# Asking for a part's scores one fill sooner, and inverting row sums ahead of a copy, in a masked attention layer

## The diff under test

In TensorE's step the two scores of part 2 (the third part) of unit v + 1 are asked for ahead of the first fill of part 1, not behind it. In VectorE's step the reciprocal of the row sums stands ahead of the copy of the weighted values, where it stood behind the first copy of a fill.

```diff
@@ block.tensor
                     score(v + 1, 1, 0)
                     score(v + 1, 1, 1)
                     turn(v, 0, 0, 1, 2, 3)
-                    turn(v, 1, 0)
                     score(v + 1, 2, 0)
                     score(v + 1, 2, 1)
-                    turn(v, 1, 1, 2, 3)
+                    turn(v, 1, 0, 1, 2, 3)
                     turn(v, 2, 0)
                     score(v + 1, 3, 0)
                     score(v + 1, 3, 1)
@@ block.vector
                     add_sums(v - 1)
+                    invert_sums(v - 1)
                     copy_ctx(v - 1)
                     mask_scores(v + 1, 1, 0)
                     mask_scores(v + 1, 1, 1)
                     copy(v, 0)
-                    invert_sums(v - 1)
                     mask_scores(v + 1, 2, 0)
                     mask_scores(v + 1, 2, 1)
```

## The program it belongs to

```python
mask = adj.astype(jnp.float32) + jnp.eye(n, dtype=jnp.float32)
q = (h @ Wq.T + bq).reshape(n, N_HEADS, D_K)
k = (h @ Wk.T + bk).reshape(n, N_HEADS, D_K)
v = (h @ Wv.T + bv).reshape(n, N_HEADS, D_K)
scores = jnp.einsum('nhd,mhd->hnm', q, k) / jnp.sqrt(jnp.float32(D_K))
scores = jnp.where(mask[None, :, :] == 0, jnp.float32(-1000000000.0), scores)
attn = jax.nn.softmax(scores, axis=-1)
ctx = jnp.einsum('hnm,mhd->nhd', attn, v).reshape(n, D_MODEL)
attn_out = ctx @ Wo.T + bo
h1 = _layer_norm(h + attn_out, ln1_g, ln1_b)
ff = jax.nn.relu(h1 @ W1.T + b1) @ W2.T + b2
h2 = _layer_norm(h1 + ff, ln2_g, ln2_b)
```

## The kernel as it stood

| what | before |
|---|---|
| time, median of 3 runs (lowest to highest) | 2282.34 us (2282.15 to 2283.8) |
| the profiled execution: its time, its span | 2282.16 us, 2280.3 us |
| PE busy | 2244.7 us (98%) |
| PEld busy | 1766.3 us (77%) |
| ACT busy | 1923.8 us (84%) |
| DVE busy | 1863.3 us (82%) |
| POOL busy | 1009.8 us (44%) |

### One profiled run, no edit

How to read it: one execution, slowest core, us unless ns; L and a number is a source line. 1 busy time by engine, 2 the same in 40 slices (tenths; PEclk the granted TensorE clock), 3 DMA queues, 4 the chain that set the end, 5 groups by cost and what they waited for, 6 DMA issues and landing times. The chain is left out here.

```text
span 2280.3 us, 50408 instructions
## 1 busy us (share of the span) xinstructions
PE 2244.7 (98%) x19968; PEld 1766.3 (77%) x19968; DVE 1863.3 (82%) x3776; ACT 1923.8 (84%) x2724; POOL 1009.8 (44%) x592
## 2 busy tenths in 40 slices
PE   8999999999999999999999999999999999899997
PEld 4688888888888888888888888888888888667665
DVE  4788888988888888888888988888898888645544
ACT  4499999999999999999999999999999999822221
POOL 6175555555555555555555555555555551000000
PEclk9999999999999999999999999999999999999999
DMA  9632222222222222276222222222222220301110
GB/s 310 225 116 83 86 83 85 78 83 82 80 86 84 82 82 87 78 181 171 87 87 87 87 87 87 87 84 88 82 80 84 82 82 27 98 21 53 56 38 19
DMA packets 152279, 208.80 MB, mean 92 GB/s; under 512 B 16880, under 2 KB 77296, under 8 KB 151280
## 3 DMA queue, kind: packets, MB, share of 16 engines
q1 hardware_dynamic: 151120, 201.39, 29.7%
q0 software_dynamic: 928, 4.19, 0.5%
HBM read 178.26 MB, written 23.07 MB: 88 GB/s over the span
## 5 line engine op out<-in xcount | busy, mean ns | idle before, releaser
L118 POOL TENSOR_SCALAR mask<-adj_part 128x512 bf16<-128x512 int32 x504 | 967.5, 1925 | 877.9 <-DMA adj_part<-in_adj 679.9
L784 DVE CUSTOM_DVE_ANT_0 exps<-score_ps,mask 128x1024 f32<-128x1024 f32 x1024 | 1220.8, 1220 | 39.9 <-PE score_ps L643 26.9
L757 ACT ACTIVATE exps<-exps,neg_max 128x2048 f32<-128x2048 f32 x512 | 1020.4, 1997 | 3.3 <-DVE neg_max L795 3.3
L679 PEld LDWEIGHTS turn_ps<-ident,exps 128*128 128x128 f32 x8192 | 917.5, 140 | 54.4 <-ACT exps L757 2.3
L679 PE MATMUL turn_ps<-ident,exps 128*128 128x128 f32 x8192 | 956.8, 272 | 2.8 <-ACT turned_sb L745 2.5
L745 ACT ACTIVATE turned_sb<-turn_ps 128x512 f32<-128x512 f32 x1536 | 830.8, 597 | 77.5 <-PE turn_ps L679 65.9
L643 PE MATMUL score_ps<-k_stack,q_stack 128*128 128x512 f32 x2048 | 611.1, 420 | 1.5 <-DVE part_max L784 1.5
L695 PE MATMUL turn_ps<-turned_sb,v_sb 128*32 128x256 f32 x8192 | 468.6, 381 | 0.0
L643 PEld LDWEIGHTS score_ps<-k_stack,q_stack 128*128 128x128 f32 x2048 | 336.7, 189 | 117.0 <-issue 53.4
L695 PEld LDWEIGHTS turn_ps<-turned_sb,v_sb 128*32 128x32 f32 x8192 | 253.1, 110 | 175.3 <-issue 21.1
L807 DVE COPY turned_sb<-turn_ps 128x512 f32<-128x512 f32 x512 | 351.2, 686 | 7.5 <-PE turn_ps L679 7.5
(11 more groups left out here) (57 smaller groups left out, 666.8 us busy)
## 6 DMA issues: line engine op xcount, KB each, us to landing
adj_part<-in_adj SPq DMA_DIRECT2D x496, 256.0 KB, 2.8
q_stack<-q_halves SPq DMA_DIRECT2D x256, 64.0 KB, 2.3
q_halves<-turned_sb SPq DMA_DIRECT2D x16, 512.0 KB, 4.7
k_stack<-k_halves SPq DMA_DIRECT2D x16, 512.0 KB, 8.5
exps<-in_x_T SPq DMA_DIRECT2D x8, 512.0 KB, 11.7
k_stack<-exps SPq DMA_DIRECT2D x32, 128.0 KB, 6.2
k_halves<-turned_sb SPq DMA_DIRECT2D x8, 512.0 KB, 5.3
ctx_rows<-ctx_rows_sb SPq DMA_DIRECT2D x64, 64.0 KB, 2.5
```

The costliest lines, as they stand in the source:

```text
L118: nc.gpsimd.tensor_scalar(mask[buf][:, c * CONV:(c + 1) * CONV], adj_part[c % 2][:, :], 0.0, MASKED, ALU.is_equal, ALU.mult).then_inc(adj_ ...
L679: last = nc.tensor.transpose(bank_of(v, FILLS * k + f)[:, j * P:(j + 1) * P], part[:, kt * P:(kt + 1) * P], ident[:, :])
L757: nc.scalar.activation(exps[s][:, cols], exps[s][:, cols], ACT.Exp, bias=neg_max[:, b, s:s + 1], scale=1.0, accum_out=half_sums[:, b, half ...
L784: nc.vector.tensor_tensor_reduce(out=exps[s][:, part_of(u, k)], in0=score_ps[s][:, :], in1=mask[u // GROUP % 2 * PAIRED + s][:, k * WIDE:( ...
```

## Timing with the edit

Slower: a run takes 4.2% more time than it did.

| what | before | after |
|---|---|---|
| time, median | 2282.24 us (2281.97 to 2283.8, 4 runs) | 2378.67 us (2377.15 to 2381.5, 4 runs) |
| ratio, 95% interval | 1 | 1.0422 (1.0404 to 1.0441) |
| the profiled execution: its time, its span | 2282.16, 2280.3 us | 2378.86, 2377.0 us |
| PE busy | 2244.7 us (98%) | 2270.3 us (96%) |
| PEld busy | 1766.3 us (77%) | 1757.2 us (74%) |

The change costs 96.4 us. The work is the same (50408 instructions in both, ScalarE's busy time within 0.1 us) and so is the granted clock, so the time has gone into waiting.

What follows compares the result with a forecast made beforehand. The loop between TensorE and ScalarE (copy, last exponential, copy that frees a bank) was taken to bound the step. A loss of 0.8 us in each of 127 steps, 102 us, gave 2384 us, 8 in 10 between 2352 and 2402.

Steps and rivals of the forecast that it cites:

- The place of the wait: TensorE's 28 transposes reusing the bank of part 1's fill 1: restart near 1010.85 to 1010.9 instead of 1010.05.
- The delay of the fill: Part 1's fill 0, behind four score matmuls (about 1.0 us) and VectorE's maximum (0.06): ScalarE's copy starts 1.06 us later.
- The spare time: ScalarE's copy of part 1's fill 1, before TensorE reuses its bank: some 0.35 us to spare.
- The wait taken away: TensorE's weight load: its 0.23 us wait for VectorE goes, worth only some 0.08 us to the matmuls.
- The forecast saving of 0.08 us: TensorE's matmuls, from the weight load's removed wait for VectorE: some 0.08 us, already hidden in the new wait.
- The reciprocal: VectorE's step: the reciprocal moves into idle time; no size of its own given.
- The size: Whole kernel: 0.8 us more in each of 127 steps, 102 us, giving 2384 us.
- The rival: ScalarE's idle time swallows its lag, TensorE never waits for the bank; 0.08 us off each step, 2272 us; faster 0.05.

## Review

### Why the prediction was right

The main cause of the 96.4 us: putting the scores ahead of one fill delays that fill by four matmuls, and ScalarE, which has to copy it before its last exponential, passes the delay on to the copy that frees a PSUM bank for TensorE, so that TensorE waits 0.74 us in every step. With that exponential cut to half its columns (which leaves out part of the result), the changed kernel took 2281.35 us, beside 2282.73 us for the kernel before, although the scores stood in their new place; the same cut in the kernel before took 2281.26 us and so is worth nothing by itself.

- The place of the wait. The prediction put it at the transposes that reuse the bank of part 1's fill 1, behind the copy that follows the exponential. There it is: they start 7.61 us after the step's first score matmul instead of 6.87 us. With VectorE freeing that bank in ScalarE's place, the weight load's wait fell from 0.98 to 0.43 us and the time to 2328.84 us.
- The delay of the fill. It was put at 1.06 us: 1.0 for the four score matmuls and 0.06 for a new wait on VectorE's maximum. This term was too large. Measured from the step's first score matmul, ScalarE's copy of the fill started 0.93 us later (4.40 us instead of 3.47) and the copy behind the exponential 0.95 us later (6.88 instead of 5.93). Some of the miss lies in the start before the change: it was reckoned from the pace of the copies as 1006.59, as soon as the fill was there, and the trace has it at 1006.65.
- The spare time. 0.35 us had been forecast from the copy's end to the reuse of its bank, less some latency. The trace has 0.34 us, and the changed kernel shows some 0.13 us from the copy's end to the transposes, so 0.21 us was free and 0.95 - 0.21 = 0.74 us is the wait.
- The wait taken away. The weight load's 0.23 us wait for VectorE, ahead of the fourth part's scores, was forecast to go and a smaller one, ahead of the third part's, to come. It only moved from the one to the other and is 0.23 us still; the score group that has it takes 1.08 us up to the next run in both kernels, so nothing was saved there. The forecast saving of 0.08 us was left out of the sum, as hidden in the new wait, so this step changed little in the size.
- The reciprocal. It was forecast to move into idle time. With TensorE's new order alone the kernel took 2379.62 us, as with both, so moving it gained nothing beside that order. Moving it in the old order was not tried.
- The size. 0.8 us a step was forecast for 127 steps, 2384 us; it was 0.77 us a step, and 2378.67 us. The rival, that ScalarE's idle time would swallow the delay, failed for the reason given: the chain starts anew from TensorE's own fill in every step. ScalarE does have more idle time now (70.9 / 58 = 1.22 us a step, where it was 27.3 / 61 = 0.45), but 0.83 us of it is the wait for the late fill itself, ahead of the chain, where it can take up no delay.

### What to carry to other kernels

When an instruction is put earlier on one engine, ask what it pushes back and which engine waits for that in order: here a fill 1 us later held a 2 us exponential that nothing had bound to it but ScalarE's program order, and the copy behind it freed a bank. The spare time of the buffer that such a chain frees, read as the distance from the end of the copy to the reuse, says how much delay is free; here it was 0.34 us by that reading and 0.21 us once the 0.13 us from the copy's end to the transposes is taken off, less than the 0.95 us by which the chain was late. Where two labels name different releasers for one wait, compare the start of the waiter with the end of both: the one that ended just before it is the likely cause.

### What the runs showed of the hardware that was not expected

The exponential of 1024 columns took 1.14 us, where 1.07 us had been reckoned from 2.00 us for 2048 columns and 0.60 us for a copy of 512; the line through the two points missed by 0.07 us, and one point was another function's.
